# Causal attention in an eight-core transformer kernel: score maxima of four heads in one product, exponentials of two heads in one bank, the last keys padded one weight piece sooner

## The chip, the cores and the metric

The kernel runs on the 8 cores of one Trainium2 chip, two cores for each of four sequences. Its time is that of the slowest core, in microseconds (us), launch included. A core has TensorE (PE, matrix products into PSUM, which has 8 banks of 128 x 512 fp32), VectorE (DVE), ScalarE (ACT), GpSimd (POOL) and SyncE (SP, which issues the DMAs here). Each engine runs its own instructions in order and waits on semaphores for the others.

## What is computed

Two transformer layers. The change lies in the attention of the first, for 512 tokens, 16 heads of 8 features (cut):

```python
q = (x @ Wq).reshape(b, t, h, d) * scale
k = (x @ Wk).reshape(b, t, h, d) * scale
v = (x @ Wv).reshape(b, t, h, d)
dot = jnp.einsum('bqhd,bkhd->bhqk', q, k)
dot = jnp.where(causal[None, None], dot, -jnp.inf)
attn = jax.nn.softmax(dot, axis=-1)
out = jnp.einsum('bhqk,bkhd->bqhd', attn, v).reshape(b, t, h * d)
return out @ Wo
```

Behind it come a layer norm and a mixture of experts, then a second layer with another attention and another mixture of experts.

## The kernel before

`add_causal_attention` works on four groups `g` of four heads. The scores are computed twice: once with queries on the partitions, only to find each query's maximum, and once with keys on the partitions, where the maximum is already subtracted (it rides along as a row of the operand), for the exponentials.

**Maxima.** A group has 8 score units `s`: one pair of heads and one tile `i` of 128 queries. `scores(g, s)` on PE makes one product per head into a bank of its own (at least 256 columns; 128*(i+1) are needed), then adds the causal triangle on the diagonal block with one bf16 product per head; `maximum(g, s)` on DVE reduces both banks. Units take banks 0, 1 and 2, 3 in turn, so a unit waits for the maximum two units before. `turn_maxima(g)` (PE) transposes the maxima once all units are reduced, and `add_maxima(g)` (DVE) adds them to the stacked queries.

**Exponentials.** `key_scores(g, u)` (PE) and `exp(g, u)` (ACT) have 12 units `u` for a group, 6 for a pair of heads: for each head 512 columns of key tile 0, 384 + 128 columns of tiles 1 and 3, 256 columns of tile 2. Each fills a bank; units alternate between two banks, so a unit waits for the exponential two units before. In the last group four banks are in turn.

**Values.** `values(g, j)` multiplies the exponentials by the values, `copy_out(g)` (ACT) copies the sum from PSUM, `sums(g)` (PE) turns it, `normalise(g)` (DVE) divides.

**Order.** Each engine goes through `periods`: `before()` and then `body(p)` for p = 0 to 4, written out by hand. In period p PE turns the maxima of group p, makes the first two score units of group p+1, the values of group p-1, and then the key units of group p with the remaining score units of p+1 between them (`if ahead and u in (...)`). ACT and DVE also round and stack the queries and keys of group p+2 (`round_keys`, `round_queries`, `stack_keys`, `stack_queries`), in periods 0 and 1. `before()` holds the score units of group 0, with the projections of groups 2 and 3 between them. Period 3 (`last_scores`) has no scores ahead, and `end` closes.

**GpSimd.** `pad_keys(g)` copies the four heads' stacked keys into zeroed slabs, so that a product over all 128 partitions meets only one head; `scores(g, 0)` waits for it (`k_padded`). Between the pads GpSimd splits weights for later layers, piece by piece (`prepare_weights`: a copy, L1942, and a difference, L1951); the pieces come from DRAM through two buffers (`raw`).

Line numbers that the prediction uses: L485/L492 projections, L515/L517 score products, L519 their causal triangle, L529 turned maxima, L545 key-score products, L547 their triangle, L557 values, L565 sums, L671 exponentials, L676 copy_out, L717 stack_queries, L725 stack_keys, L736 maxima, L743 add_maxima, L802 pads, L109 and L117 a small modulation computed on the side in period 0.

Of the kernel before, what the change touches and what calls it, by code (L numbers as in the profile page):

```python
# [22 lines left out]
P = 128  # L23
# [12 lines left out]
HG = 4  # L36
# [369 lines left out]
def add_causal_attention(nc, ps, xT, xP, hT, vall, wqk, wv, output, gate, k, keys, selection, raw_split, start, background):  # L406
# [9 lines left out]
    with ExitStack() as ctx:  # L416
# [14 lines left out]
        NST = 3 * HG  # L431
        PIECES = 5
# [19 lines left out]
        NS = 2 * NB  # L452
# [14 lines left out]
        block = ctx.enter_context(nc.Block())  # L467

# [10 lines left out]
        def _(pe):  # L479
# [20 lines left out]
            def scores(g, s):  # L500
                pair, i = divmod(s, NB)
# [6 lines left out]
                wait_past(pe, max_ready, g * NS + s - 1)  # L508
                w = max(i + 1, 2) * P
                tile = slice(i * P, (i + 1) * P)  # L510
                for n, bank in enumerate(score_banks(s)):
                    h = 2 * pair + n
                    if g == 0:
                        r = slice(h * QW, (h + 1) * QW)
                        pe.matmul(ps[:, bank, 0:w], qst[0][r, tile], kst[0][r, 0:w], start=True, stop=False, skip_group_check=True)  # L515
                    else:
                        pe.matmul(ps[:, bank, 0:w], qst[g % 2][:, tile], keys[g * HG + h][:, 0:w], start=True, stop=False, skip_group_check=True)  # L517
                for bank in score_banks(s):
                    mm = pe.matmul(ps[:, bank, tile], k["ident_bf"], k["causal_bf"], start=False, stop=True, skip_group_check=True)  # L519
                mm.then_inc(scores_ready, 1)  # L520

            def turn_maxima(g):
                pe.wait_ge(max_ready, NS * (g + 1))
# [8 lines left out]
            def key_scores(g, u):  # L532
# [5 lines left out]
                if g < NG - 1 or u < 2:  # L538
                    wait_past(pe, exp_ready, g * NST + u - 1)
                elif u >= 4:  # L540
                    pe.wait_ge(exp_ready, LAST + u - 3)
                h, kind = bank_of(u)
                bank = exp_bank(g * NST + u)
                for j, c in PARTS[kind]:
                    pe.matmul(bank[:, c:c + T - j * P], keys[g * HG + h][:, j * P:(j + 1) * P], qmax[:, j * P:T], start=(c == 0), stop=False, skip_group_check=True)  # L545
                for _, c in PARTS[kind]:
# [3 lines left out]
            def values(g, j):  # L550
# [3 lines left out]
                pe.wait_ge(exp_ready, NST * g + HALF + 2 * (kind_of[j] + 1))  # L554
# [22 lines left out]
            def before():  # L577
# [7 lines left out]
                for s in range(NS):  # L585
                    scores(0, s)
                    if s in (1, 4):
                        project_queries(2 + s // 4)
                    elif s in (2, 5):
                        project_keys(2 + s // 4)  # L590
                    elif s != 3:
                        if s > 3:
                            pe.wait_ge(kept, 3)
                        keep_clock(pe, k, ps[:, 7, :], 3)

            def last_scores(g):
                turn_maxima(g)
                values(g - 1, 0)
                for u in range(NST):
# [5 lines left out]
                    elif u == 3:  # L605
                        values(g - 1, 2)
                    elif u == 5:
                        spread_gates()
                    elif u == 6:
                        sums(g - 1)  # L610
                    elif u == 10:
                        values(g, 0)
# [9 lines left out]
            def body(p):  # L622
# [14 lines left out]
                for u in range(NST):  # L637
# [10 lines left out]
                    if ahead and u in (2, 4, 5, 6, 7, 8):  # L648
                        scores(p + 1, (2, 4, 5, 6, 7, 8).index(u) + 2)
# [4 lines left out]
        def _(act):  # L654
# [10 lines left out]
            def exp(g, u):  # L665
# [4 lines left out]
                w = WIDTHS[kind]  # L670
                act.activation(pT[:, (g * HG + h) % NPT, kind * T:kind * T + w], exp_bank(n)[:, 0:w], ACT.Exp, scale=SCALE).then_inc(exp_ready, 1)  # L671
# [41 lines left out]
        def _(ve):  # L713
            def stack_queries(g):
                ve.wait_ge(q_rounded, g + 1)
                wait_past(ve, scores_ready, NS * (g - 1))
# [3 lines left out]
            def stack_keys(g):  # L720
                ve.wait_ge(k_rounded, g + 1)
                if g == 3:
                    ve.wait_ge(scores_ready, NS)
# [4 lines left out]
            def maximum(g, s):  # L728
                pair, i = divmod(s, NB)
                ve.wait_ge(scores_ready, g * NS + s + 1)  # L730
# [1440 lines left out]
```

## Time and profile before

| | |
|---|---|
| median of 3 runs | 267.79 us (267.74 to 267.89) |
| profiled execution | 268.48 us, span of its slowest core (core 2) 266.7 us |
| spans of the other cores | 264.3 to 265.7 us |
| PE busy | 250.0 us, 94% of the span |
| DVE / ACT / POOL busy | 68% / 55% / 50% |
| causal attention | from about 12 us to about 81 us of the span |

The span runs from a core's first to its last instruction; 268.48 - 266.7 = 1.78 us lie around it. In the timelines a row is an instruction, or several alike one after another (xN), with its start, its length, and in brackets how long its engine stood idle before it and what ended that.

### The profile page before, as it was taken

To read this page: it belongs to the slowest core of one execution; us is meant where nothing else is said; L and a number is where in the kernel's file an instruction comes from. 1 tells how busy PE (TensorE), PEld (TensorE's weight loads), DVE (VectorE), ACT (ScalarE), POOL (GpSimd) and SP (SyncE) were. 2 spreads that over 40 slices of the span, in tenths; PEclk is the share of its full clock that TensorE was granted. 3 is DMA by queue.
4 is the path that set the end of the run, shared out by engine and by line. 5 is a ranking of instruction groups with operands and counts; after the bars stand their busy time and mean duration, and the time that the engine had idled before them with its cause. 6 is when DMAs were issued, how large, how long until landed. Compare 5 with 4: busy or idle time off the path is not lost. (4 is left out here: it accounts for less than half of the span.)

```text
span 266.7 us, 4869 instructions; the slowest of 8 cores (264.3 to 266.7 us)
## 1 busy us (share of the span) xinstructions
PE 250.0 (94%) x1683; PEld 188.6 (71%) x1683; DVE 180.9 (68%) x424; ACT 146.7 (55%) x275; POOL 132.9 (50%) x193
## 2 busy tenths in 40 slices
PE   8998879798999999999889999999999998899995
PEld 6545656566566678778556777789989884599994
DVE  2467885737716799999796686778858572582563
ACT  4533736345574655365525757746656566578900
POOL 9538998988701299930171387368857400100000
PEclk9999999799999999999999999999999999999999
DMA  5850323122000553000015300000000000000000
GB/s 111 270 122 0 98 68 123 71 81 79 12 0 0 151 196 130 20 4 0 0 40 180 158 0 1 2 0 2 0 5 0 2 0 2 0 0 2 1 0 20
DMA packets 6455, 13.02 MB, mean 49 GB/s; under 512 B 1696, under 2 KB 4000, under 8 KB 6304
## 3 DMA queue, kind: packets, MB, share of 16 engines
q1 hardware_dynamic: 6432, 12.72, 15.7%
q8 instruction: 13, 0.21, 0.3%
q14 instruction: 10, 0.08, 0.1%
HBM read 12.59 MB, written 0.13 MB: 48 GB/s over the span
## 5 line engine op out<-in xcount | busy, mean ns | idle before, releaser
L671 ACT ACTIVATE cau_pT<-ps 128x512 f32<-128x512 f32 (+1 forms) x48 | 24.1, 529 | 26.3 <-PE ps L547 26.3
L1250 DVE CUSTOM_DVE_ANT_0 ps<-ps,rel_diag 128x512 f32<-128x512 f32 x32 | 22.3, 700 | 15.4 <-PE ps L973 14.0
L736 DVE TENSOR_REDUCE cau_negmax<-ps 128x2 f32<-128x256 f32 (+3 forms) x32 | 25.6, 821 | 8.6 <-PE ps L519 8.4
L1154 ACT ACTIVATE rel_probs<-ps,rel_negmax 128x512 f32<-128x512 f32 x32 | 21.9, 689 | 11.7 <-DVE rel_negmax L1250 11.1
L1159 ACT COPY rel_pT<-ps 128x512 f32<-128x512 f32 x31 | 18.1, 583 | 11.8 <-PE ps L1054 11.8
L67 PE MATMUL ps<-idle 128*128 128x256 bf16 x146 | 21.9, 291 | 2.6 <-DVE ln_modulated L368 1.2
L1951 POOL TENSOR_TENSOR up_lo<-raw,up_hi 128x512 fp32r<-128x512 f32 (+1 forms) x18 | 23.6, 1310 | 1.4
L1545 PE MATMUL ps<-h_hi,up_hi 128*128 128x512 f32 (+1 forms) x68 | 24.1, 354 | 0.0
L1546 PE MATMUL ps<-h_lo,up_hi 128*128 128x512 f32 (+1 forms) x68 | 23.1, 340 | 0.0
L1547 PE MATMUL ps<-h_hi,up_lo 128*128 128x512 f32 (+1 forms) x68 | 23.1, 340 | 0.0
L67 PEld LDWEIGHTS ps<-idle 128*128 128x128 bf16 x146 | 14.9, 107 | 7.4 <-issue 2.0
L1054 PE MATMUL ps<-const,rel_probs 128*128 128x128 f32 x128 | 19.2, 274 | 0.1
L1621 ACT CAST m_hid_hi<-m_hidden 128x512 fp32r<-128x512 f32 x17 | 10.6, 622 | 15.1 <-DVE m_hidden L1665 13.9
L1019 PE MATMUL ps<-pe,rel_g 128*128 128x132 f32 x128 | 17.2, 276 | 0.0
L1723 PE MATMUL ps<-m_hidden,down 128*128 128x256 f32 x64 | 16.7, 383 | 0.0
L1791 DVE TENSOR_TENSOR m_hidden<-ps,m_acts 128x512 f32<-128x512 f32 x16 | 11.0, 691 | 7.6 <-PE ps L1742 6.3
L1054 PEld LDWEIGHTS ps<-const,rel_probs 128*128 128x128 f32 x128 | 14.6, 141 | 2.1 <-issue 0.6
L1645 DVE TENSOR_TENSOR m_hid_lo<-m_hidden,m_hid_hi 128x512 fp32r<-128x512 f32 x17 | 14.9, 877 | 1.3
L1019 PEld LDWEIGHTS ps<-pe,rel_g 128*128 128x128 f32 x128 | 15.6, 190 | 0.1
L1545 PEld LDWEIGHTS ps<-h_hi,up_hi 128*128 128x128 f32 x68 | 12.8, 189 | 2.2 <-ACT m_acts L1633 0.3
L1405 POOL MEMSET r_stack<- 128x512 f32 (+1 forms) x2 | 0.8, 418 | 27.1 <-POOLq L194 27.1
L1547 PEld LDWEIGHTS ps<-h_hi,up_lo 128*128 128x128 f32 x68 | 12.8, 188 | 1.6
(323 smaller groups left out, 677.3 us busy)
## 6 DMA issues: line engine op xcount, KB each, us to landing
raw<-in_up SPq DMA_DIRECT2D x8, 512.0 KB, 3.9
down<-in_down SPq DMA_DIRECT2D x1, 2176.0 KB, 10.5
raw<-in_down SPq DMA_DIRECT2D x2, 512.0 KB, 3.4
const_own<-in_own SPq DMA_DIRECT2D x1, 522.0 KB, 9.4
raw<-in_pe SPq DMA_DIRECT2D x1, 512.0 KB, 3.1
raw<-in_wp SPq DMA_DIRECT2D x1, 512.0 KB, 3.4
wqk<-in_wqk SPq DMA_DIRECT2D x1, 512.0 KB, 7.8
wqk<-in_wqk SPq DMA_DIRECT2D x1, 384.0 KB, 4.9
```

The costliest lines, as they stand in the source:

```text
L67: pe.matmul(bank[:, 0:TQ], k["idle"][:, 0:P], k["idle"], start=True, stop=True, skip_group_check=True)
L671: act.activation(pT[:, (g * HG + h) % NPT, kind * T:kind * T + w], exp_bank(n)[:, 0:w], ACT.Exp, scale=SCALE).then_inc(exp_ready, 1)
L736: ve.tensor_reduce(negmax[:, i, col:col + QW + 1:QW], ps[:, first:first + 2, 0:(i + 1) * P], AX_X, ALU.max, negate=True).then_inc(max_read ...
L1019: mm = pe.matmul(DIAG[:, i, m * REG:(m + 1) * REG], g32[n % 3][:, lo:lo + P], pe_32[:, m, keys], start=True, stop=True, skip_group_check=True)
L1054: tr = pe.transpose(bank[:, jj * TQ + i * P:jj * TQ + (i + 1) * P], probs[:, n % 2, i, j * P:(j + 1) * P], k["ident"])
L1154: act.activation(probs[:, n % 2, i, :], S(i), ACT.Exp, bias=negmax[:, n, i:i + 1], scale=-1.0).then_inc(exp_ready, 1)
L1159: act.copy(pT[:, n % NPT, 2 * half:2 * half + 2, :].rearrange("p j q -> p (j q)"), TURN).then_inc(copied, 1)
L1250: ve.tensor_tensor_reduce(S(i), S(i), diag_of(n, i), -1.0, -NEG, ALU.add, ALU.min, negmax[:, n, i:i + 1]).then_inc(max_ready, 1)
L1545: pe.matmul(out, w_hi, h_hi, start=True, stop=False, skip_group_check=True)
L1546: pe.matmul(out, w_hi, h_lo, start=False, stop=False, skip_group_check=True)
L1547: return pe.matmul(out, w_lo, h_hi, start=False, stop=True, skip_group_check=True)
L1951: pool.tensor_tensor(parts[n][1][:, to], src, rounded.bitcast(F32), ALU.subtract).then_inc(raw_split, 1)
```

## The change

The score units of groups 1 to 3 become six: tile 0 of all four heads in one bank (one product of 4 x 128 columns, read from four places of the key slab), tile 1 of all four heads in two banks (2 x 256 columns each), and tiles 2 and 3 in pairs as before. The causal triangle is added to the heads of a bank by one product whose operand is the triangle read again and again. Group 0 keeps its eight units. Of the key units, the two of 256 columns of a pair become one of 512, so that a group has ten, and ten exponentials. GpSimd pads group 3's keys after 4 further weight pieces, not 5 (group 2's after 5, as before). In `before()` the projections of groups 2 and 3 move one or two units later. The order numbers follow: the remaining score units stand after key units 2, 4, 6, 7.

```diff
-        NST = 3 * HG
-        PIECES = 5
+        NST = 5 * HG // 2
+        PIECES = (5, 4)
...
+        FIRST_UNITS = tuple((i, pair) for pair in (0, 2) for i in range(NB))
+        units_of = lambda g: FIRST_UNITS if g == 0 else ((0, 0), (1, 0), (2, 0), (2, 2), (3, 0), (3, 2))
+        heads_of = lambda g, i: HG if g > 0 and i < 2 else 2
...
-        exp_bank = lambda n: ps[:, 4 + n % 2, :] if n < LAST else ps[:, (4, 5, 0, 3)[(n - LAST) % 4], :]
+        exp_bank = lambda n: ps[:, 4 + n % 2, :] if n < LAST else ps[:, (0, 3, 4, 5)[(n - LAST) % 4], :]
...
-            pair, n = divmod(u, 6)
-            return 2 * pair + n % 2, n // 2
+            pair, n = divmod(u, 5)
+            return (2 * pair + n % 2, n // 2) if n < 4 else (2 * pair, 2)
...
+                tile, banks = slice(i * P, (i + 1) * P), score_banks(s)[:1 if g > 0 and i == 0 else 2]
+                w = max(i + 1, 2) * P if g == 0 else (i + 1) * P
+                per_bank = heads_of(g, i) // len(banks)
+                for n, bank in enumerate(banks):
+                    h, out = first + n * per_bank, ps[:, bank, 0:per_bank * w]
...
-                for bank in score_banks(s):
-                    mm = pe.matmul(ps[:, bank, tile], k["ident_bf"], k["causal_bf"], start=False, stop=True, skip_group_check=True)
+                for bank in banks:
+                    diagonal = ps[:, bank, 0:per_bank * w].rearrange("p (h c) -> p h c", c=w)[:, :, tile]
+                    mm = pe.matmul(diagonal, k["ident_bf"], k["causal_bf"].unsqueeze(1).broadcast_to([P, per_bank, P]), start=False, stop=True, skip_group_check=True)
...
-                    if s in (1, 4):
-                        project_queries(2 + s // 4)
-                    elif s in (2, 5):
-                        project_keys(2 + s // 4)
-                    elif s != 3:
+                    if s in (2, 6):
+                        project_queries(2 + s // 6)
+                    elif s in (3, 7):
+                        project_keys(2 + s // 6)
+                    else:
...
-                    if ahead and u in (2, 4, 5, 6, 7, 8):
-                        scores(p + 1, (2, 4, 5, 6, 7, 8).index(u) + 2)
+                    if ahead and u in (2, 4, 6, 7):
+                        scores(p + 1, (2, 4, 6, 7).index(u) + 2)
...
-                for _ in range(2 * PIECES):
+                for _ in range(2 * PIECES[g - 2]):
                     next(tasks, None)
-                pool.wait_ge(raw_split, PIECES * (g - 1))
+                pool.wait_ge(raw_split, sum(PIECES[:g - 1]))
```

What this does to the order of instructions, at the three places that matter. On PE at the start of period 1, from the turned maxima of group 1 (L529 before, L539 of the changed kernel) to the values of group 0. Before:

```order
L529 MATMUL ps<-const,cau_negmax 128x128 [waits mod0_ready,cau_mx]
L529 MATMUL ps<-const,cau_negmax 128x128 x3
L517 MATMUL ps<-up_lo,cau_qst 128x256 [waits cau_mx,cau_kpad,cau_qst]
L517 MATMUL ps<-up_lo,cau_qst 128x256
L519 MATMUL ps<-const_bf 128x128 x2
L517 MATMUL ps<-up_lo,cau_qst 128x256 [waits cau_mx]
L517 MATMUL ps<-up_lo,cau_qst 128x256
L519 MATMUL ps<-const_bf 128x128 x2
```

Changed (cau_mx counts maxima, cau_kpad pads):

```order
L539 MATMUL ps<-const,cau_negmax 128x128 [waits mod0_ready,cau_mx]
L539 MATMUL ps<-const,cau_negmax 128x128 x3
L526 MATMUL ps<-up_lo,cau_qst 128x512 [waits cau_mx,cau_kpad,cau_qst]
L529 MATMUL ps<-const_bf 128x512
L526 MATMUL ps<-up_lo,cau_qst 128x512 [waits cau_mx]
L526 MATMUL ps<-up_lo,cau_qst 128x512
L529 MATMUL ps<-const_bf 128x2x128 x2
```

The first two units have grown from 1024 to 1536 fp32 columns and from 512 to 1024 bf16 columns.

On PE at the end of period 1, behind the second pair's first key units. Before:

```order
L517 MATMUL ps<-up_lo,cau_qst 128x512 [waits cau_mx]
L517 MATMUL ps<-up_lo,cau_qst 128x512
L519 MATMUL ps<-const_bf 128x128 x2
L545 MATMUL ps<-cau_qmax,up_hi 128x384 [waits cau_exp]
L545 MATMUL ps<-cau_qmax,up_hi 128x128
L547 MATMUL ps<-const_bf 128x128 x2
L545 MATMUL ps<-cau_qmax,up_hi 128x256 [waits cau_exp]
L547 MATMUL ps<-const_bf 128x128
L545 MATMUL ps<-cau_qmax,up_hi 128x256 [waits cau_exp]
L547 MATMUL ps<-const_bf 128x128
L529 MATMUL ps<-const,cau_negmax 128x128 [waits cau_mx]
```

Changed:

```order
L526 MATMUL ps<-up_lo,cau_qst 128x512 [waits cau_mx]
L526 MATMUL ps<-up_lo,cau_qst 128x512
L529 MATMUL ps<-const_bf 128x128 x2
L556 MATMUL ps<-cau_qmax,up_hi 128x384 [waits cau_exp]
L556 MATMUL ps<-cau_qmax,up_hi 128x128
L558 MATMUL ps<-const_bf 128x128 x2
L556 MATMUL ps<-cau_qmax,up_hi 128x256 [waits cau_exp]
L556 MATMUL ps<-cau_qmax,up_hi 128x256
L558 MATMUL ps<-const_bf 128x128 x2
L539 MATMUL ps<-const,cau_negmax 128x128 [waits cau_mx]
```

The last wait for an exponential (cau_exp) ahead of the turned maxima is gone.

On DVE in period 0, from the small modulation to the maxima's sum. Before:

```order
L725 SCALAR_TENSOR_TENSOR cau_kst<-cau_khi,const,wqk 128x512 [waits cau_kr]
L736 TENSOR_REDUCE cau_negmax<-ps 128x2 [waits cau_sc] x2
L717 SCALAR_TENSOR_TENSOR cau_qst<-cau_qhi,const,wqk 128x512 [waits cau_sc,cau_qr]
L736 TENSOR_REDUCE cau_negmax<-ps 128x2 [waits cau_sc] x4
L743 TENSOR_TENSOR cau_qmax<-cau_qst,ps 128x512 [waits cau_st,cau_qst,cau_mt]
```

Changed:

```order
L740 SCALAR_TENSOR_TENSOR cau_kst<-cau_khi,const,wqk 128x512 [waits cau_kr]
L754 TENSOR_REDUCE cau_negmax<-ps 128x2 [waits cau_sc] x2
L732 SCALAR_TENSOR_TENSOR cau_qst<-cau_qhi,const,wqk 128x512 [waits cau_sc,cau_qr]
L754 TENSOR_REDUCE cau_negmax<-ps 128x2 [waits cau_sc] x2
L761 TENSOR_TENSOR cau_qmax<-cau_qst,ps 128x512 [waits cau_st,cau_qst,cau_mt]
```

Two of the four maxima behind stack_queries have gone; the two that are left are the widest, of 1024 columns.

## Rows read from the trace of the kernel before

**Rows 1.** The page: the span, and the granted clock in 40 slices.
```profile
span 266.7 us, 4869 instructions; the slowest of 8 cores (264.3 to 266.7 us)
...
PEclk9999999799999999999999999999999999999999
```

**Rows 2.** Spans and mean granted clock of three cores.
```profile
core 0: 264.3 us, clock 1.000
...
core 2: 266.7 us, clock 0.994
...
core 4: 265.7 us, clock 1.000
```

**Rows 3.** Timeline of PE, core 0, all of period 2 (start, length).
```profile
51.29 0.60 PE L529 MATMUL ps<-const,cau_negmax 128*128 128x128 f32 x4
51.65 0.48 PE L517 MATMUL ps<-up_lo,cau_qst 128*128 128x256 f32 x2
51.97 0.29 PE L519 MATMUL ps<-const_bf 128*128 128x128 bf16 x2
52.07 0.48 PE L517 MATMUL ps<-up_lo,cau_qst 128*128 128x256 f32 x2
...
54.24 0.51 PE L545 MATMUL ps<-cau_qmax,up_lo 128*128 128x512 f32 x1
...
57.29 0.36 PE L545 MATMUL ps<-cau_qmax,up_lo 128*128 128x256 f32 x1
...
61.99 0.71 PE L517 MATMUL ps<-up_lo,cau_qst 128*128 128x512 f32 x2
62.64 0.48 PE L545 MATMUL ps<-cau_qmax,up_lo 128*128 128x384 f32 x2
...
63.93 0.38 PE L545 MATMUL ps<-cau_qmax,up_lo 128*128 128x256 f32 x1 [0.44 <-ACT cau_pT L671]
...
64.22 0.61 PE L529 MATMUL ps<-const,cau_negmax 128*128 128x128 f32 x4
```

**Rows 4.** Timeline of DVE, core 0, end of period 2.
```profile
60.91 0.69 DVE L736 TENSOR_REDUCE cau_negmax<-ps 128x2 f32<-128x512 f32 x1 [0.39 <-PE ps L519]
61.79 2.30 DVE L736 TENSOR_REDUCE cau_negmax<-ps 128x2 f32<-128x768 f32 x2 [0.19 <-PE ps L519]
```

**Rows 5.** Timeline of DVE, core 2, period 0 behind the modulation.
```profile
28.08 1.19 DVE L109 SCALAR_TENSOR_TENSOR mod_size<-mod_size,mod 128x2 f32<-128x2 f32 x1
...
32.43 1.84 DVE L717 SCALAR_TENSOR_TENSOR cau_qst<-cau_qhi,const,wqk 128x512 fp32r<-128x512 f32 x1
...
35.45 2.30 DVE L736 TENSOR_REDUCE cau_negmax<-ps 128x2 f32<-128x768 f32 x2 [0.24 <-PE ps L519]
```

**Rows 6.** Timeline of POOL, core 2: a weight piece and group 2's pads.
```profile
27.98 1.27 POOL L1951 TENSOR_TENSOR up_lo<-raw,up_hi 128x512 fp32r<-128x512 f32 x1
...
33.79 2.96 POOL L802 CAST up_lo<-cau_kst 32x512 fp32r<-32x512 f32 x4
```

**Rows 7.** Timelines of ACT, core 0, periods 2 and 3: copy_out of groups 1 and 2.
```profile
57.05 0.58 ACT L676 COPY cau_o<-ps 128x512 f32<-128x512 f32 x1
...
70.20 0.58 ACT L676 COPY cau_o<-ps 128x512 f32<-128x512 f32 x1
```

**Rows 8.** Core 4: timeline of POOL, the tenth weight piece and group 3's pads.
```profile
48.13 0.61 POOL L1942 CAST pe_hi<-raw 128x512 fp32r<-128x512 f32 x1 [1.99 <-DMA raw<-in_pe]
...
50.18 2.61 POOL L802 CAST up_lo<-cau_kst 32x512 fp32r<-32x512 f32 x4
```

**Rows 9.** Core 4: PE's first score unit of period 2.
```profile
52.89 0.47 PE L517 MATMUL ps<-up_lo,cau_qst 128*128 128x256 f32 x2 [1.16 <-issue]
```

**Rows 10.** Core 2, single microseconds: busy time of PE, PEld, DVE, ACT, POOL, granted clock, DMA.
```profile
48.00:49.00 1.00, 0.01 (x1) 0.01 (x1) 1.00 (x3) 0.54 (x1) 0.94 (x2) 1.00 0.18 66
49.00:50.00 1.00, 1.00 (x5) 0.84 (x6) 0.67 (x2) 0.00 (x0) 0.87 (x3) 0.75 0.00 0
...
52.00:53.00 1.00, 1.00 (x6) 0.65 (x5) 1.00 (x1) 0.39 (x1) 1.00 (x1) 0.54 0.00 0
```

More of the change, by code:

```diff
@@ L467, in add_causal_attention, with keys_of @@
         block = ctx.enter_context(nc.Block())
+        def keys_of(g, h, count, lo, hi):
+            slab = keys[g // 2].rearrange("p (s t) -> p s t", t=T)
+            at = (g % 2) * HG + h
+            return slab[:, at:at + count, lo:hi] if count > 1 else slab[:, at, lo:hi]
         def periods(before, body):
@@ L500, in scores @@
             def scores(g, s):
-                pair, i = divmod(s, NB)
+                i, first = units_of(g)[s]
                 if s == 0:
@@ L537, in key_scores @@
                     pe.wait_ge(k_stacked, 2)
-                if g < NG - 1 or u < 2:
+                if g < NG - 1:
                     wait_past(pe, exp_ready, g * NST + u - 1)
-                elif u >= 4:
-                    pe.wait_ge(exp_ready, LAST + u - 3)
+                elif u >= 2:
+                    pe.wait_ge(exp_ready, LAST + max(u - 3, 0))
                 h, kind = bank_of(u)
                 bank = exp_bank(g * NST + u)
-                for j, c in PARTS[kind]:
-                    pe.matmul(bank[:, c:c + T - j * P], keys[g * HG + h][:, j * P:(j + 1) * P], qmax[:, j * P:T], start=(c == 0), stop=False, skip_group_check=True)
-                for _, c in PARTS[kind]:
+                pieces = [(h, j, c) for j, c in PARTS[kind]] if kind < 2 else [(h + m, 2, m * 2 * P) for m in range(2)]
+                for head, j, c in pieces:
+                    pe.matmul(bank[:, c:c + T - j * P], keys_of(g, head, 1, j * P, (j + 1) * P), qmax[:, j * P:T], start=(c == 0), stop=False, skip_group_check=True)
+                for _, _, c in pieces:
                     mm = pe.matmul(bank[:, c:c + P], k["ident_bf"], k["future_bf"], start=False, stop=True, skip_group_check=True)
@@ L584, in before @@
                 pe.wait_ge(start["rounded"], 2)
[L585 removed]
+                for s in range(len(FIRST_UNITS)):
                     scores(0, s)
[L587 to L591 removed]
+                    if s in (2, 6):
[3 more added lines that the diff above has]
+                    else:
                         if s > 3:
[L593 removed]
+                            pe.wait_ge(kept, 1)
                         keep_clock(pe, k, ps[:, 7, :], 3)
@@ L728, in maximum @@
             def maximum(g, s):
-                pair, i = divmod(s, NB)
-                ve.wait_ge(scores_ready, g * NS + s + 1)
+                i, h = units_of(g)[s]
+                ve.wait_ge(scores_ready, units_before(g) + s + 1)
                 if s == 0:
@@ L733, in maximum @@
                     ve.wait_ge(zeroed, 1)
-                first = score_banks(s)[0]
-                col = 2 * pair * QW + MAXROW
-                ve.tensor_reduce(negmax[:, i, col:col + QW + 1:QW], ps[:, first:first + 2, 0:(i + 1) * P], AX_X, ALU.max,
+                bank, heads, w = score_banks(s)[0], heads_of(g, i), (i + 1) * P
+                src = ps[:, bank:bank + (1 if g > 0 and i == 0 else 2), 0:w if heads == 2 else (HG * P)]
+                if heads == HG:
+                    src = src.rearrange("p b (h c) -> p (b h) c", c=w)
+                col = h * QW + MAXROW
+                ve.tensor_reduce(negmax[:, i, col:col + (heads - 1) * QW + 1:QW], src, AX_X, ALU.max,
                                  negate=True).then_inc(max_ready, 1)
@@ L765, in before @@
                 stack_keys(0)
-                for s in range(NS):
+                for s in range(len(FIRST_UNITS)):
                     maximum(0, s)
@@ L781, in body @@
                     scale_weights()
-                for s in range(NS):
+                for s in range(len(units_of(1))):
                     if ahead:
@@ L1976, in build_program @@
         ln_sems = {n: Shared(sem(f"ln_{n}")) for n in LN_SEMS}
-        keys = [t[:].rearrange("p u n -> p (u n)")[:, i * T:(i + 1) * T] for t in (up1_hi, up1_lo) for i in range(8)]
+        keys = [t[:].rearrange("p u n -> p (u n)")[:, 0:8 * T] for t in (up1_hi, up1_lo)]
         def banks_of(ps, ntok):
```

36 lines of the change are left out of this document (18 added, 18 removed).

## The prediction, made before the changed kernel had run

> **What bounds the kernel now.** I read the spans of the cores first, then the timelines of PE, DVE, ACT and GpSimd through the attention, then the waits. The execution took 268.48 us with a span of 266.7; the 1.78 us around it do not change. Core 2 is the slowest, and the only one whose mean clock is not 1.000 [rows 1, 2]: around 49 to 53 us the granted clock stood at half, 1.2 GHz instead of 2.4, after PE had done next to nothing from 48 to 49 us [rows 10]. The slowest core without that is core 4, at 265.7 us, which with 1.78 makes 267.5; the median of the runs shown is 267.79, 0.69 below the profiled execution and 0.3 above that. So I take the shape of a period from core 0, which nothing disturbs, and judge the end by cores 4 and 0. Behind the attention PE goes on almost without a gap and nothing waits for work of a fixed date, so what the attention gains on a core should arrive at its end.
>
> A period of the attention, on core 0 in period 2, goes from one row of turned maxima to the next, 51.29 to 64.22, 12.93 us [rows 3]. PE waits little: 0.44 for an exponential just before the last key unit. But DVE ends the period almost at the same time: its last maximum ends at 61.79 + 2.30 = 64.09 [rows 4], 0.13 ahead of the turned maxima. A period is thus PE's work plus a short tail that two chains share: exponential to last key unit, and last score unit to last maximum. Both must shorten, or the change gives nothing.
>
> **Prices, from rows 3.** The clock is at its upper level there. A pair of fp32 products of 256 columns with its triangle takes 52.07 - 51.65 = 0.42, 0.32 of it products (51.97 - 51.65) and 0.10 the 256 bf16 columns of the triangle. A pair of 512 columns with the triangle takes 62.64 - 61.99 = 0.65. The new unit of tile 0 is one product of 512 fp32 columns, like a pair of 256 (0.32), and 512 bf16 columns (0.20): 0.52. That of tile 1 is a pair of 512 with 512 bf16 columns: 0.75. Together 1.27 for 0.84 now, 0.43 more ahead of the first key unit; the four units that stay behind cost what they cost, and two of 0.42 are gone. In a group PE saves 0.41 on scores, and on key units two times about 0.1 (a pair of 256 columns with its triangle, 0.42, for two single ones of about 0.25). The bounds for the new forms, which no row shows: nothing dearer by column, or, if reading the keys and the triangle in pieces halves the rate, 0.64 more for the 1536 fp32 columns and 0.42 more for the 1024 bf16 columns, in each of three groups. I take the first, since the columns that follow one another are still 128, as in the products of one triangle.
>
> **Period 2, step by step from its start.** Turned maxima 0.36, first two score units 1.27, then values to the first key unit as now (54.24 - 52.07 - 0.42 = 1.75): key unit 0 at 3.4, now 2.95. From there to key unit 4 as now, 57.29 - 54.24 = 3.05: 6.45, and 0.42 for it. The sums wait for copy_out, which now ends 57.05 + 0.58 - 54.24 = 3.39 behind key unit 0 [rows 7]: 6.8, so they go at 6.9 and take 0.4. Then score unit 3 (three tiles wide, 0.53) at 7.3, key units 5 and 6 (0.36 each), score unit 4 (0.65) at 8.55, key unit 7 (0.42), score unit 5 at 9.6, key units 8 and 9 to about 11.1. For the last maximum the same delay as now: the two that end at 64.09 are 0.96 and 1.23 long, so the last begins at 62.86, 0.87 behind its score unit at 61.99. Maximum 4 begins at 8.55 + 0.87 = 9.4 and ends at 10.65; maximum 5 follows at once and ends at 11.8; turned maxima at 11.9. **Period 2: 11.9 for 12.93, -1.0.** DVE's tail ends it now, no exponential; PE stands idle about 0.8 before it.
>
> **Period 1** is the same with roundings and stacks added; they lie where ACT and DVE have room, except stack_queries ahead of maximum 4, which I give 0.25. 12.15 for 13.2 on core 0: **-1.0**.
>
> **Period 0 and before.** In `before()` the last score unit no longer follows two projections at a distance of one unit, and PE feeds DVE a little sooner: the last maximum ends about 0.2 earlier. In period 0 DVE is the chain: on core 2 stack_queries at 32.43 takes 1.84, and the last two maxima end at 37.75 [rows 5]. Four maxima stand behind stack_queries today, two of 256 and 512 columns a pair of banks (1.6 together) and the 2.30; afterwards two of 1.23. That is 3.9 less 2.4, a gain of 1.5, against which stands that maximum 3 now ends near 32.7 instead of 32.5 (its score unit waits on PE for an exponential) and the modulation comes 0.4 later, partly hidden. I take 1.1 together: **-1.3 with before()**. 1.84 is long because GpSimd is at work: L109 works on 2 columns and takes 1.19, ending at 29.27, just behind GpSimd's piece, which ends at 29.25 [rows 5, 6]. The length of stack_queries is a throw of the dice between about 0.7 and 1.9, and I leave it.
>
> The Trainium skill (SBUF — State Buffer, Who interferes with whom) has one rule for this: DVE and GpSimd share a port pair, an exclusive lock. L109's row agrees; by that rule the sum stays, only which of the two is late would change with the phase.
>
> Group 2's pads are not moved. On core 2 they end at 33.79 + 2.96 = 36.75 [rows 6], 0.2 earlier with the rest, and the first score unit of period 1 would go at about 37.0: just clear. Where DVE was lucky, as on core 4, these pads become the bound, and period 0 gives 0.4 only.
>
> **Group 3's pads.** On core 4 they begin at 50.18, because the tenth piece waited 1.99 for its DMA, and end at 52.79; PE's first score unit of period 2 goes at 52.89 after 1.16 idle [rows 8, 9]. With one piece fewer they can begin when piece nine ends, 48.13 - 1.99 = 46.1, and end at 48.8, ahead of even the earlier period 2 (about 49.5). **The wait of 1.16 goes; without the move it would grow by what periods 0 and 1 gain.** On core 0 there is none to lose.
>
> **Period 3** has no scores. PE saves about 0.1 on key units. But copy_out stands behind exponential 4, which was 256 columns and becomes 512 of the second tile: it ends later by 0.2 for the length and 0.2 for PE's longer unit. Copy_out ends at 70.78 now [rows 7] and the sums follow it at once, so they are 0.4 later, and PE is behind. **+0.3.**
>
> **The sum.** Core 0: -1.3 - 1.0 - 1.0 + 0.3 = -3.0, to 261.3. Core 4: -0.4 in period 0, -1.5 in period 1 (13.7 there), -1.0 and -1.16 in period 2, +0.3: -3.8, to 261.9. Core 2 without its half clock would be like them. The slowest: 261.9 + 1.78 + the 0.3 between median and that reckoning = **264.0 us**, 1.4% faster.
>
> **The rivals.**
> 1. *The clock falls in the new gaps.* PE will idle 0.8 at the end of periods 1 and 2 and some 1.5 at the end of period 0 (its last key unit ends near 35.0, the turned maxima go near 36.6), with a fall seen after one idle microsecond [rows 10]. Against it: in period 0 PE idles about 1.1 in one piece already today, on six cores, and none fell. A fall lasts some 3.4 us at half clock (49.5 to 52.9) and costs up to 1.7 at the head of a period, where PE is the bound: 265.7. One slow core is enough.
> 2. *The new forms cost more.* Halved rate for the fp32 columns alone: 3 x 0.64 = 1.9, 265.9; for the triangle of tile 1 alone, 0.6. Both and all: 3.2, 267.2. No row speaks for it, and none shows such an operand. The Trainium skill (SBUF — State Buffer, The DMA port swizzle) says that any non-contiguous PSUM pattern slows matmuls a good deal; that would hit the triangle of tile 1, which writes two blocks of 128, and by that rule the time is 264.6 or a little more.
> 3. *Group 2's pads bind on all cores.* If DVE is fast, the pads (36.55) hold the first score unit; 0.9 of period 0 is lost: 264.9.
> 4. *Nothing comes of it*: the two chains of a period give way to a third (the exponentials, at two banks). They fit above with 0.1 to 0.3 to spare, three units in a row. 267.8.
> 5. *Slower.* The clock falls at all three handovers of one core: 3 x 1.7 = 5.1 against 3.8 gained, 269.1. It decides from the third fall on; two still leave a gain.
>
> **How the numbers follow.** The forecast 0.46, rival 1 0.22, rival 2 0.12, rival 3 0.11, rival 4 0.03, rival 5 0.06. Faster by over 0.2% (about what a measurement of this kernel can tell from no change): 0.91; same 0.03; slower 0.06. The likeliest case alone spans 263.2 to 264.8; the range reaches up to rivals 1 and 2: 263.1 to 266.4.
>
> **What would show it.** Right: on an undisturbed core turned maxima 11.8 to 12.3 apart in periods 1 and 2, ended by DVE's last maximum, PE idle before them; the first two score units 1.2 to 1.3 long; group 3's pads done before 49.5 and no wait for them; sums of period 3 about 0.4 later behind key unit 4. Wrong: an exponential that ends a period, score units of tile 0 over 0.6 long, a clock row below 1.00 behind a handover, or a later stage that waits for something that the attention no longer hides.

## The result, and the profile after

The changed kernel takes **263.56 us** (median of 4 executions, 262.99 to 263.88), the kernel before 267.84 beside it (267.74 to 268.29, 4). The ratio is **0.9835, 95% interval [0.9814, 0.9856]**: 1.65% faster. The forecast was 264.0 (263.1 to 266.4), with 0.91 on faster. Where cores of one die ran at a lower clock for a whole execution, that execution is left out of every ratio below.

The page and the spans of the cores, as in [rows 1, 2]:
```profile
span 261.2 us, 4793 instructions; the slowest of 8 cores (260.8 to 261.2 us)
...
PEclk9999999999999999999999999999999999999999
```
```profile
core 0: 261.2 us, clock 0.998
...
core 2: 260.9 us, clock 1.000
...
core 4: 260.9 us, clock 0.998
```
Before, the cores lay 2.4 us apart (264.3 to 266.7), now 0.4. Nowhere do the 40 slices, which are those of core 0, show a fallen clock, and no other core's mean is below 0.998.

PE on core 0, all of period 2 (start, length, line, operation, shape, idle time before it), which answers to [rows 3]:
```profile
48.94 0.66 PE L539 MATMUL ps<-const,cau_negmax 128*128 128x128 f32 x4 [0.80 <-DVE cau_negmax L754]
49.35 0.48 PE L526 MATMUL ps<-up_lo,cau_qst 128*128 128x512 f32 x1
49.67 0.39 PE L529 MATMUL ps<-const_bf 128*128 128x512 bf16 x1
49.71 0.81 PE L526 MATMUL ps<-up_lo,cau_qst 128*128 128x512 f32 x2
50.37 0.39 PE L529 MATMUL ps<-const_bf 128*128 128x256 bf16 x2
50.69 1.71 PE L568 MATMUL ps<-cau_pT,vall 128*32 128x512 f32 x16
...
58.50 0.71 PE L526 MATMUL ps<-up_lo,cau_qst 128*128 128x512 f32 x2
...
59.56 0.48 PE L556 MATMUL ps<-cau_qmax,up_lo 128*128 128x256 f32 x2
...
60.72 0.65 PE L539 MATMUL ps<-const,cau_negmax 128*128 128x128 f32 x4 [0.55 <-DVE cau_negmax L754]
```
DVE's last two maxima of that period, as in [rows 4]:
```profile
58.31 2.36 DVE L754 TENSOR_REDUCE cau_negmax<-ps 128x2 f32<-128x1024 f32 x2 [0.33 <-PE ps L529]
```
The period is 60.72 - 48.94 = 11.78 us. The two new units take from 49.35 to 50.69, 1.34. The key units end at 60.17, and PE stands idle for 0.55, until DVE's last maximum has ended at 60.67. The wait of 0.44 for an exponential, ahead of the last key unit, no longer shows.

Period 0 behind the modulation on core 2, DVE and then GpSimd, as in [rows 5, 6]:
```profile
27.78 1.30 DVE L105 TENSOR_SCALAR mod_sign<-mod 128x2 f32<-128x2 f32 x1
...
29.85 1.77 DVE L740 SCALAR_TENSOR_TENSOR cau_kst<-cau_khi,const,wqk 128x512 fp32r<-128x512 f32 x1
...
33.28 0.73 DVE L732 SCALAR_TENSOR_TENSOR cau_qst<-cau_qhi,const,wqk 128x512 fp32r<-128x512 f32 x1
33.94 2.35 DVE L754 TENSOR_REDUCE cau_negmax<-ps 128x2 f32<-128x1024 f32 x2
```
```profile
27.77 1.28 POOL L1969 TENSOR_TENSOR up_lo<-raw,up_hi 128x512 fp32r<-128x512 f32 x1
...
29.81 1.27 POOL L1969 TENSOR_TENSOR up_lo<-raw,up_hi 128x512 fp32r<-128x512 f32 x1
...
33.52 2.98 POOL L820 CAST up_lo<-cau_kst 32x512 fp32r<-32x512 f32 x4
```
stack_queries fell from 1.84 to 0.73, but stack_keys, which began 0.04 behind a piece of GpSimd, took 1.77 (1.10 before). Both hold on all eight cores. In the kernel before six cores had the long stack_queries, 1.83 to 1.85, and a period 0 of 14.05 to 14.08 us. Cores 3 and 4 had the short one and 12.95 and 12.97; DVE on core 4 there:
```profile
33.03 0.73 DVE L717 SCALAR_TENSOR_TENSOR cau_qst<-cau_qhi,const,wqk 128x512 fp32r<-128x512 f32 x1
```
Now period 0 takes 12.64 to 12.70 on every core. So it gave 1.4 on the six and 0.3 on the two: some 1.1 of the gain of period 0 goes with the length of stack_queries.

Group 3's pads and the first score unit of period 2 on core 4, as in [rows 8, 9]:
```profile
45.07 2.97 POOL L820 CAST up_lo<-cau_kst 32x512 fp32r<-32x512 f32 x4
```
```profile
48.96 0.47 PE L526 MATMUL ps<-up_lo,cau_qst 128*128 128x512 f32 x1
```
The pads end at 48.04, and the idle 1.16 of PE is gone. Last, copy_out and the sums of period 3 on core 0, ACT (as in [rows 7]) and PE:
```profile
67.14 0.58 ACT L691 COPY cau_o<-ps 128x512 f32<-128x512 f32 x1
```
```profile
67.77 0.66 PE L576 MATMUL ps<-const,cau_o 128*128 128x128 f32 x4 [0.38 <-ACT cau_o L691]
```

### The profile page after: what moved, and what is told of

The parts are those of the page before. It is cut to its first block and busy times, and to the rows that moved or that the text cites. A ratio compares the mean times of both kernels' runs of the same rounds, so it can differ in the third digit from the quotient of the medians.

```text
span 261.2 us, 4793 instructions; the slowest of 8 cores (260.8 to 261.2 us)
## 1 busy us (share of the span) xinstructions
PE 245.7 (94%) x1656; PEld 184.2 (71%) x1656; DVE 179.7 (69%) x418; ACT 145.3 (56%) x267; POOL 132.9 (51%) x193
## 3 DMA queue, kind: packets, MB, share of 16 engines
q1 hardware_dynamic: 6432, 12.72, 16.4%
## 5 line engine op out<-in xcount | busy, mean ns | idle before, releaser
L686 ACT ACTIVATE cau_pT<-ps 128x512 f32<-128x512 f32 x40 | 22.8, 601 | 19.9 <-PE ps L558 19.8
L754 DVE TENSOR_REDUCE cau_negmax<-ps 128x2 f32<-128x768 f32 (+5 forms) x26 | 24.7, 973 | 5.8 <-PE ps L529 5.7
L1969 POOL TENSOR_TENSOR up_lo<-raw,up_hi 128x512 fp32r<-128x512 f32 (+1 forms) x18 | 22.9, 1275 | 1.4
L1960 POOL CAST up_hi<-raw 128x512 fp32r<-128x512 f32 (+1 forms) x18 | 13.5, 751 | 1.6
```

The costliest lines, as they stand in the source:

```text
L686: act.activation(dst, src, ACT.Exp, scale=SCALE).then_inc(exp_ready, 1)
L754: ve.tensor_reduce(negmax[:, i, col:col + (heads - 1) * QW + 1:QW], src, AX_X, ALU.max, negate=True).then_inc(max_ready, 1)
L1969: pool.tensor_tensor(parts[n][1][:, to], src, rounded.bitcast(F32), ALU.subtract).then_inc(raw_split, 1)
```

## The experiments

All were timed in five rounds beside the kernel before. The table gives the ratio to it and, from each profile on core 0, the starts of the turned maxima (start of period 0 to end of period 2) and of the last turn, that of the normalised output, behind period 3. The differences between them are the periods.

| kernel | ratio [95%] | starts on core 0, us | periods |
|---|---|---|---|
| before | 1 | 24.05, 38.12, 51.29, 64.22, 78.56 | 14.07, 13.17, 12.93, 14.34 |
| after | 0.9835 [0.9814, 0.9856] | 24.00, 36.69, 48.94, 60.72, 75.45 | 12.69, 12.25, 11.78, 14.73 |
| 1 pads only | 0.9979 [0.9964, 0.9995] | 23.52, 37.59, 51.17, 64.13, 78.47 | 14.07, 13.58, 12.96, 14.34 |
| 2 keys only | 0.9979 [0.9963, 0.9996] | 24.13, 38.06, 51.20, 64.12, 78.86 | 13.93, 13.14, 12.92, 14.74 |
| 3 scores only | 0.9838 [0.9823, 0.9853] | 24.14, 36.80, 49.11, 61.26, 75.64 | 12.66, 12.31, 12.15, 14.38 |
| 4 pads late | 1.0011 [0.9996, 1.0026] | 24.10, 36.80, 48.95, 66.13, 80.86 | 12.70, 12.15, 17.18, 14.73 |
| 5 copy sooner | 0.9812 [0.9786, 0.9837] | 23.89, 36.61, 48.87, 60.66, 74.81 | 12.72, 12.26, 11.79, 14.15 |
| 6 units sooner | 0.9836 [0.9809, 0.9863] | 24.01, 36.72, 48.98, 60.54, 75.22 | 12.71, 12.26, 11.56, 14.68 |
| 7 late, filled | 0.9927 [0.9901, 0.9953] | 24.31, 36.97, 49.13, 63.31, 78.04 | 12.66, 12.16, 14.18, 14.73 |
| 8 roundings ahead | 0.9789 [0.9764, 0.9814] | 24.25, 35.35, 47.13, 60.02, 74.17 | 11.10, 11.78, 12.89, 14.15 |
| 9 short last maximum | 0.9833 [0.9791, 0.9876] | 24.15, 36.32, 48.59, 59.83, 74.56 | 12.17, 12.27, 11.24, 14.73 |
| 10 all pads sooner | 0.9743 [0.9723, 0.9764] | 24.01, 35.12, 46.90, 58.68, 72.82 | 11.11, 11.78, 11.78, 14.14 |

**1. The pads' move alone**, in the kernel before, with the new order of `before()`:
```diff
-        PIECES = 5
+        PIECES = (5, 4)
...
```


> The kernel of before with two things of the change alone: group 3's pads after 4 further weight pieces, and the projections of groups 2 and 3 one or two units later in before(). Score and key units as before (8 and 12). My theory: on the cores whose first score unit of period 2 waited for the pads (core 4: 1.16 us) that wait goes, and before() gives about 0.2: the slowest core about 1 us shorter, 266.8. All of the rest of the 4.3 us that the whole change gave is in the two merges. Rival (the move of the pads is most of it, since the slowest core sets the time): 265 or less. Rival (the pads were covered on the core that counts): 267.8, no change.

Measured 0.2% faster, 0.56 us, half of the 1 us expected. In the kernel before four of eight cores had a wait ahead of the first score unit of period 2 (0.41, 0.70, 1.16 and 0.41 on cores 1, 3, 4 and 7); here no core has one, so the move does what it says. But it costs something in period 1: on seven cores that is now 13.55 to 13.58 us, where core 0 had 13.17. The pads run beside stack_queries there (45.08 to 48.04 on core 0), and stack_queries takes 1.14, where it took 0.74:
```profile
46.42 1.14 DVE L717 SCALAR_TENSOR_TENSOR cau_qst<-cau_qhi,const,const_own 128x512 fp32r<-128x512 f32 x1
```

**2 and 3. One merge without the other.** Experiment 2 keeps the change but takes the scores of two heads in a unit, as before; experiment 3 keeps the merged scores but has twelve key units, with the exponentials of one head to a bank.
```diff
-        units_of = lambda g: FIRST_UNITS if g == 0 else ((0, 0), (1, 0), (2, 0), (2, 2), (3, 0), (3, 2))
+        units_of = lambda g: FIRST_UNITS if g == 0 else FIRST_UNITS
-        heads_of = lambda g, i: HG if g > 0 and i < 2 else 2
+        heads_of = lambda g, i: 2
...
-                    if ahead and u in (2, 4, 6, 7):
-                        scores(p + 1, (2, 4, 6, 7).index(u) + 2)
+                    if ahead:
+                        for n, at in enumerate((2, 4, 4, 5, 6, 7)):
+                            if at == u:
+                                scores(p + 1, n + 2)
...
```


> The changed kernel with the eight score units of before in every group (two heads each, a bank for each head, at least 256 columns), placed behind the same key work as before; ten key units and exponentials, pads and before() as changed. My theory: a period is ended by DVE's last maximum as well as by the last exponential, and the first is untouched, so merging the key units alone gives some 0.15 us for a period, less 0.3 in period 3: about 0.2 under the pads-only kernel, 266.6. Rival (the turnaround of the exponentials, two banks in turn, is what bounds a period; the 0.44 us wait before the last key unit goes, three times): 265.5. Reading: compare with e1_pads_only.

```diff
-        NST = 5 * HG // 2
+        NST = 3 * HG
...
-                    if ahead and u in (2, 4, 6, 7):
-                        scores(p + 1, (2, 4, 6, 7).index(u) + 2)
+                    if ahead and u in (2, 5, 7, 8):
+                        scores(p + 1, (2, 5, 7, 8).index(u) + 2)
```


> The changed kernel with the twelve key units and exponentials of before, the six score units of the change between them (behind key units 2, 5, 7, 8), pads and before() as changed. My theory: the score units that stay behind the first key unit are 0.8 us less PE work in a period and DVE has one wait less, so key unit 11 comes 0.6 us sooner in each of periods 0 to 2; its wait for an exponential remains. About 1.8 us under the pads-only kernel: 265.0. Together with the keys (0.2) that is less than the two give at once. Rival (both tails of a period must shorten, so that neither merge alone gives anything): 266.8. Rival (scores are all of it): 263.6.

Both keep the pads' move and the new order of `before()`. With these two, the merged scores have the whole gain, 0.9838 against 0.9835; I had expected 265.0, and the last rival, 263.6, is what came (263.67). The merged keys leave the ratio of experiment 1. On core 0 the four periods of experiment 2 are 0.22 shorter in sum (54.73 for 54.95), as expected, but in the time another thing goes against it. In four of the six executions behind its ratio the clock fell on one or two cores, in the profiled one on core 5 in period 0, around a gap of 0.92:
```profile
34.29 0.89 PE L526 MATMUL ps<-up_hi,cau_qst 128*128 128x384 f32 x2 [0.92 <-DVE cau_negmax L756]
```
```profile
35.00:36.00 1.00, 1.00 (x8) 0.91 (x7) 0.55 (x1) 0.00 (x0) 0.87 (x3) 0.50 0.00 0
```
The granted clock is the third figure from the end, 0.50, and period 0 takes 15.21 us there, 13.93 on core 0.

Why the merged scores have so much more, the end of period 2 says. Keys only, DVE and PE on core 0:
```profile
61.77 2.30 DVE L756 TENSOR_REDUCE cau_negmax<-ps 128x2 f32<-128x768 f32 x2 [0.20 <-PE ps L529]
```
```profile
64.12 0.55 PE L539 MATMUL ps<-const,cau_negmax 128*128 128x128 f32 x3 [0.49 <-DVE cau_negmax L756]
```
The exponential's wait of 0.44 went, a wait of 0.49 for DVE came, and the period stayed at 12.92. Scores only:
```profile
58.83 2.36 DVE L754 TENSOR_REDUCE cau_negmax<-ps 128x2 f32<-128x1024 f32 x2 [0.40 <-PE ps L529]
```
```profile
60.97 0.38 PE L556 MATMUL ps<-cau_qmax,up_lo 128*128 128x256 f32 x1 [0.44 <-ACT cau_pT L686]
...
61.26 0.64 PE L539 MATMUL ps<-const,cau_negmax 128*128 128x128 f32 x4
```
Here the exponential's wait is still there, yet both ends came forward: DVE's from 64.09 - 51.29 = 12.80 behind the period's start to 61.19 - 49.11 = 12.08, the last key unit from 12.64 to 11.86. The key units stand between score units on PE, so fewer score units bring them forward too. On top of that, the merged keys give 0.37 in period 2 and 0.06 in period 1, and take 0.35 to 0.40 in period 3.

Period 0 has another part in it. With scores only stack_queries takes 0.73 or 0.74 on all eight cores, with pads only it takes 1.83 to 1.86 on seven of them. The eighth, core 6, has the short one, and its period 0 is 12.96 where core 0 has 14.07 and scores only has 12.66. So 1.1 of the 1.4 in period 0 came with the short stack_queries, and 0.3 from the shorter chain, less what stack_keys lost. That the merged scores shorten stack_queries by moving it to another moment of GpSimd's work is my reading; no run holds that moment fixed.

**4 and 7. The pads late again**, in the changed kernel; in experiment 7 PE also gets 14 idle products of 256 bf16 columns ahead of the first score unit of period 2.
```diff
-        PIECES = (5, 4)
+        PIECES = (5, 5)
...
+                if p == 2:
+                    keep_clock(pe, k, ps[:, 1, :], 14)
```


> The changed kernel with group 3's pads after 5 further weight pieces, as before the change. My theory: piece nine ends near 45.4 us, the tenth needs its DMA (idle 0.9 to 2.0 in the trace of before) and 2 us, so the pads end between 50.5 and 51.2, while the first score unit of period 2 is ready at 49.35: PE waits 1.2 to 1.9 us there on every core, and the time is about 265.1. Rival (hidden: PE makes the time good within the period, since it stands idle 0.8 before the turned maxima): 264.4. Rival (the pads would be early enough anyway): 263.6.

> The changed kernel with group 3's pads late again (after 5 pieces) and 14 idle products of 256 columns (1.5 us) on PE between the turned maxima of group 2 and the first score unit of period 2, where the kernel with late pads stood idle 1.6 to 2.5. Theory A (with late pads, the wait itself costs 2 us and the clock that falls to half behind it on five of eight cores costs the rest): the wait stays, the clock keeps its upper level, and the slowest core ends near 263.5: 265.3 us. Theory B (the loss of 4 us is the wait and what it moves, the clock is by the way): 267 to 268, as without the products.

Without the move the whole gain is lost: 268.75 us, where I had expected 265.1 and no rival was above that. GpSimd and PE of core 6 in experiment 4, and its single microseconds (busy time of PE, PEld, DVE, ACT, POOL, then granted clock, DMA share, GB/s):
```profile
47.56 0.61 POOL L1960 CAST pe_hi<-raw 128x512 fp32r<-128x512 f32 x1 [1.72 <-DMA raw<-in_pe]
...
49.58 2.63 POOL L820 CAST up_lo<-cau_kst 32x512 fp32r<-32x512 f32 x4
```
```profile
52.31 0.77 PE L526 MATMUL ps<-up_lo,cau_qst 128*128 128x512 f32 x1 [2.38 <-issue]
```
```profile
50.00:51.00 1.00, 0.00 (x0) 0.00 (x0) 0.66 (x1) 0.00 (x0) 0.88 (x3) 1.00 0.00 0
51.00:52.00 1.00, 0.00 (x0) 0.00 (x0) 0.00 (x0) 0.00 (x0) 0.94 (x2) 0.67 0.00 0
...
57.00:58.00 1.00, 1.00 (x9) 0.10 (x1) 0.00 (x0) 0.00 (x0) 0.90 (x2) 0.50 0.12 45
58.00:59.00 1.00, 1.00 (x8) 0.62 (x12) 0.00 (x0) 0.39 (x1) 0.85 (x2) 0.92 0.00 0
```
The tenth piece waits 1.72 for its DMA, the pads end at 52.21, and PE stands idle for 2.38. Already in that gap the granted clock falls to half, 1.2 GHz of 2.4, and it stays there until 58, though PE is busy again from 52.31 on. Five of eight cores fall; idle times there are 1.62, 1.66, 2.35, 2.38 and 2.48, on the three others 1.84, 1.85 and 2.18, so the length of the gap alone does not decide. With the gap filled (core 0):
```profile
49.62 1.69 PE L67 MATMUL ps<-idle 128*128 128x256 bf16 x14
51.95 0.47 PE L526 MATMUL ps<-up_lo,cau_qst 128*128 128x512 f32 x1 [0.64 <-issue]
```
every core's clock stays at 0.998 or above, the first score unit goes hardly sooner (51.95 for 52.09 on core 0), and the ratio is 0.9927. The clock did what Theory A says; the time, 266.23, lies between the 265.3 of Theory A and the 267 to 268 of Theory B, as the wait costs more than the 2 us it was put at. Of the 1.8% that late pads cost (1.0011 against 0.9835), the wait is 0.9%, 2.5 us, and the fallen clock 0.8%, 2.2 us.

**5. copy_out one exponential sooner in period 3:**
```diff
-                    if u == (4 if p == NG - 1 else 2) and tail:
+                    if u == (3 if p == NG - 1 else 2) and tail:
```


> The changed kernel with copy_out in period 3 behind exponential 3 instead of 4 on ScalarE; nothing else. My theory: the merged key units cost period 3 what they give in period 2 (11.78 us for 11.39, since the sums wait 0.38 for copy_out behind the longer exponential); with copy_out one exponential sooner PE does not wait there, and the time falls by 0.4: about 263.2 where the changed kernel has 263.6. Rival (the wait only moves, to an exponential or the last values): no difference.

Period 3 fell from 14.73 to 14.15, and the sums go without a wait at 67.18. The ratio moved from 0.9835 to 0.9812, and the intervals overlap, so the time alone would not show it; the rows do. These 0.58 are the 0.39 that period 3 had lost to the merged keys and 0.19 more.

**6. Score units behind key units 2, 4, 5, 6** instead of 2, 4, 6, 7:
```diff
-                    if ahead and u in (2, 4, 6, 7):
+                    if ahead and u in (2, 4, 5, 6):
```


> The changed kernel with the score units behind key units 2, 4, 5, 6 instead of 2, 4, 6, 7. My theory: only period 2 is ended by the last score unit's own time; it comes 0.4 sooner, but then the last exponential ends the period 0.2 sooner than now; periods 0 and 1 are a chain of DVE without a gap behind stack_keys and do not move. 263.4, 0.2 under the changed kernel. Rival (PE's 0.8 to 1.3 idle at the end of each of three periods is given back): 262.0 to 262.6.

The ratio shows no difference (0.9836), where 0.2 us was expected. Period 2 alone became 0.22 shorter, and there PE waits for an exponential instead (0.27 ahead of the last key unit, no wait ahead of the turned maxima). The two ends of a period lie that close. What the ratio hides is the clock: in four of the five executions behind it two or three cores have a mean clock of 0.992 or 0.993, and the slowest core, 261.8 to 262.4 us, is one of them; in the fifth, which has the profile, no core fell and the slowest took 261.5. Where in the kernel those cores fell was not recorded.

**9. The last maximum of groups 1 to 3 over half its columns** (the other half is not looked at):
```diff
-                src = ps[:, bank:bank + (1 if g > 0 and i == 0 else 2), 0:w if heads == 2 else (HG * P)]
+                src = ps[:, bank:bank + (1 if g > 0 and i == 0 else 2), 0:(2 * P if (g > 0 and s == 5) else w) if heads == 2 else (HG * P)]
```


> The changed kernel, but in groups 1 to 3 the last maximum of a group reads half of its columns (256 of each head's 512), so that VectorE's last step before the turned maxima is shorter by about 1.1 us; the other half is not looked at, which leaves out a part of the computation. Everything else is as in the changed kernel. Theory A, VectorE's chain of maxima behind the last score unit ends periods 0 to 2: TensorE stands idle for 1.03, 0.80 and 0.55 us ahead of the turned maxima in the changed kernel, and would win most of this, in all 1.6 us of period; expected 262.0 us. Theory B, the chain of exponentials ends them: the wait only moves, nothing is gained, 263.5 us.

The ratio, 0.9833, has too wide an interval to tell it from the changed kernel's; so the rows have to decide. The last maximum was shorter by 0.54 (2.36 to 1.82 for the last two), not by the 1.1 that I had written. Periods 0 and 2 fell by just that, 12.69 to 12.17 and 11.78 to 11.24, as Theory A says of these two; period 1 did not (12.25, 12.27). There the first score unit stood behind group 2's pads, the forecast's rival 3:
```profile
34.04 2.98 POOL L820 CAST up_lo<-cau_kst 32x512 fp32r<-32x512 f32 x4
```
```profile
36.32 0.66 PE L539 MATMUL ps<-const,cau_negmax 128*128 128x128 f32 x4 [0.49 <-DVE cau_negmax L754]
37.12 0.47 PE L526 MATMUL ps<-up_lo,cau_qst 128*128 128x512 f32 x1
```
The pads end at 37.02; in the changed kernel they end 0.26 ahead of that unit (36.84 and 37.10).

**8 and 10. A faster version.** On top of experiment 5, ACT rounds keys and queries ahead of exponential 0, and DVE stacks both right behind the second maximum, ahead of the modulation, where it had stood idle; group 2's pads come one piece sooner. In experiment 8 group 3's stay where they were, in experiment 10 (4 and 4 pieces) they too come one piece sooner. stack_queries now also waits until `add_maxima` of the group before is done.
```diff
-        PIECES = (5, 4)
+        PIECES = (4, 5)
+                if more:
+                    round_keys(p + 2)
+                    round_queries(p + 2)
...
+                wait_past(ve, qmax_ready, g - 1)
...
                     if more and s == 1:
                         stack_keys(p + 2)
-                    if more and s == 3:
                         stack_queries(p + 2)
```


> A version meant to be faster: copy_out of period 3 one exponential sooner; round_keys and round_queries of ScalarE ahead of the first exponential of periods 0 and 1, where it stands idle 4 us, and with them stack_keys and stack_queries of DVE behind the second maximum, ahead of the modulation; group 2's pads after 4 pieces, group 3's after 5 more. My theory: in periods 0 and 1 the chain of DVE from stack_keys to the last maximum ends the period, 12.69 and 12.25 us; with both stacks out of it period 0 falls by 0.7 and period 1 by 0.3, period 3 by 0.4: 262.1. Rival (the two exponential banks or the pads bound the periods at once): only period 3's 0.4, 263.2.

> The kernel of e8_roundings_ahead, with the pads of group 3 behind 8 pieces of the splitting instead of 9 (4 and 4 instead of 4 and 5). In e8_roundings_ahead the first score unit of period 2 started at 48.65 us on core 0, 1.1 us after the turned maxima's place would have let it, because the pads had begun at 46.38 us behind the ninth piece. Theory A, this wait is all that period 2 lost (12.88 us for 11.78): it goes, and the time falls by 1.0 us to 261.5 us. Theory B, with the roundings ahead something else now sets period 2 (VectorE's maxima, or the ninth piece that the pads no longer stand behind and the splitting's own end in period 3): 262.5 us.

Experiment 8 took 262.55 us, where 262.1 was expected: period 0 gave 1.6 for an expected 0.7, and period 2 lost 1.1, which only the rival allowed for. GpSimd and PE there, then the same in experiment 10:
```profile
45.94 2.61 POOL L819 CAST up_lo<-cau_kst 32x512 fp32r<-32x512 f32 x4
```
```profile
48.65 0.47 PE L526 MATMUL ps<-up_lo,cau_qst 128*128 128x512 f32 x1 [0.86 <-issue]
```
```profile
43.62 2.63 POOL L819 CAST up_lo<-cau_kst 32x512 fp32r<-32x512 f32 x4
```
```profile
47.31 0.48 PE L526 MATMUL ps<-up_lo,cau_qst 128*128 128x512 f32 x1
```
With the pads 2.3 us sooner the wait is gone, period 2 is 11.78 again, and the time is **260.88 us** (median of 6), ratio 0.9743: 0.9% below the changed kernel, whose interval it does not touch. From the first turned maxima to the last turn it needs 48.81 us, where the changed kernel needs 51.45 and the kernel before 54.51. DVE's share in this, period 0 of experiment 10:
```profile
27.04 0.81 DVE L740 SCALAR_TENSOR_TENSOR cau_kst<-cau_khi,const,wqk 128x512 fp32r<-128x512 f32 x1
27.78 1.09 DVE L732 SCALAR_TENSOR_TENSOR cau_qst<-cau_qhi,const,wqk 128x512 fp32r<-128x512 f32 x1
...
30.81 4.26 DVE L754 TENSOR_REDUCE cau_negmax<-ps 128x2 f32<-128x768 f32 x4
```
Both stacks are done before the modulation, and the last four maxima follow each other without anything between them. How much of period 0's gain belongs to this order, and how much to group 2's pads, was not run separately.

## Why the prediction was right, and where it was not

**Prices.** The two new units were put at 1.27 us and take 1.34. Rival 2 is out: half the rate for the triangle of tile 1 alone, which writes two separate blocks of 128 columns in a bank, would have made it 0.2 more, and all of the excess is 0.07. The Trainium skill (SBUF — State Buffer, The DMA port swizzle) says that non-contiguous PSUM patterns slow matmuls considerably; these rows show 0.07 more at most, and the measurement decides.

**The steps of core 0.** Before and period 0 were put at -1.3, measured -0.05 and -1.38; period 1 -1.0, measured -0.92; period 2 -1.0, measured -1.15; period 3 +0.3, measured +0.39, from copy_out, as experiment 5 confirms. The span fell by 3.1, forecast 3.0.

**Period 0 came out by luck.** The sum left stack_queries at its 1.84, and it fell by 1.11. Against that stood two terms that were too kind. The maxima behind stack_queries were put at 3.9 and 2.4, a gain of 1.5; on core 2 they take 3.55 (34.20 to 37.75) and 2.35, a gain of 1.2. And stack_queries was to begin about 0.2 to 0.4 later; it begins 0.85 later (33.28 for 32.43), since stack_keys takes 0.67 more and the modulation came later. Without the fall of stack_queries period 0 would have given about 0.3, as it did on cores 3 and 4.

**Core 4** was put at -3.8 and fell by 4.8. The pads' 1.16 and period 1 (-1.44 for -1.5) were right; the rest of period 2 gave 1.43 for 1.0, and its first turned maxima came 0.80 sooner (24.46 to 23.66), for which the sum had nothing. Period 0 gave 0.33 for 0.4, but not for the forecast's reason: group 2's pads do not bind there, as they end at 33.48 + 2.98 = 36.46 and the first score unit goes at 36.72, 0.42 behind the start of the turned maxima, where it stood 0.36 behind them before. All eight cores now keep nearly one pattern, so that the slowest is 261.2 and not 261.9. The median lay 0.57 above the profiled execution, where I had 0.3. The one miss is 0.7 too slow, the other 0.3 too fast, so that they partly cancel and 264.0 came out 0.4 too high.

**The step that failed: "Both must shorten, or the change gives nothing."** Experiment 3 leaves the exponentials as they were and, with the pads' move, has the whole gain. Both ends of the period did come forward in it, by 0.72 and 0.78, so the sentence holds to the letter; what failed is how I read it, as two separate limits of which each needs its own merge. The chains share PE: taking score units away moves the key units and their exponentials forward as well. The merged keys, half of the change by its size, are worth nothing in the total: 0.4 in periods 1 and 2, given back in period 3 by the longer exponential 4 ahead of copy_out. By my reading "keys only" and "scores only" should each have fallen well short of the whole; only the first did. The merged scores without the pads' move were not run.

**The pads' move** I priced by the wait alone. In the changed kernel it is what the gain hangs on, and nearly half of what it saves is clock. Rival 1's mechanism exists, after about 1 us in [rows 10], around a gap of 0.92 in experiment 2 and in gaps of 1.6 us and more in experiment 4. The four executions of the changed kernel, with gaps of 0.55 to 1.03, show none of it; experiment 6 is the same kernel with two score units sooner, and most of its executions have fallen cores. So part of the result's evenness may be luck, and four executions do not tell. In rival 1 I had put one fall at up to 1.7 us of loss; in experiment 4 they come to 2.2 in the kernel's time.

**stack_queries**, called a throw of the dice, fell well (0.73), and stack_keys badly (1.77), in the same way on all eight cores of the changed kernel. The Trainium skill (SBUF — State Buffer, Who interferes with whom) says that DVE and GpSimd hold a shared port pair exclusively, so that the later one blocks: stack_keys began at 29.85 behind a piece of 29.81 to 31.08 and ended at 31.62, 0.54 after it. The trace agrees.

## What to carry to other kernels

Where two chains appear to end a stage together, ask whether they queue on one engine: then less work on that engine moves both, and an edit to one chain may be worth nothing. Ahead of the end of a stage look for the transfer or side task that the shorter stage will run into (here the pads on GpSimd, in experiments 4, 8 and 9): each gain was only as good as the place of the pads. And test each half of a combined change by itself; here one half, together with the pads' move, was the whole gain, and the other hid a small loss that a single moved line repaired. Last, look at every core before a gain is put down to the change: on six cores 1.1 us of this one came with the end of a stall that two cores had been spared before.

## What the runs showed that I had not expected

- Around gaps of 1.6 to 2.5 us in PE's work the granted clock fell to half on five of eight cores, for 3 to 7 us, although PE was busy again; 14 idle products (1.7 us) kept it up. Gaps of 1.84 to 2.18 on three other cores did nothing, while around one of 0.92 in experiment 2 it fell.
- An operation of DVE on 2 columns can take longer than one on 512: mod_sign on core 2 took 1.30 from 27.78 on, beside the piece of GpSimd of 27.77 to 29.05, while stack_queries took 0.73. On core 0 mod_sign took 0.17. It reads a single operand from SBUF.
- GpSimd's pads take 2.61 to 2.63 us alone and 2.96 to 2.98 where they run beside DVE's stack_queries (in the changed kernel, group 2 on core 2: pads from 33.52, stack_queries from 33.28 to 34.01).
